# Reordering the front and the end of a fused scan-and-expert kernel: load order, who squares, where the late scans run, and the last norms

**Profile.** How to read it: one execution, slowest core, us unless ns; L and a number is a source line. 1 busy time by engine, 2 the same in 40 slices (tenths; PEclk the granted TensorE clock), 3 DMA queues, 4 the chain that set the end, 5 groups by cost and what they waited for, 6 DMA issues and landing times.

```text
span 1857.6 us, 19583 instructions; the slowest of 8 cores (1837.5 to 1857.6 us)
## 1 busy us (share of the span) xinstructions
PE 1663.9 (90%) x7537; PEld 762.3 (41%) x7678; DVE 524.4 (28%) x698; ACT 272.6 (15%) x419; POOL 159.0 (9%) x179
## 2 busy tenths in 40 slices
PE   2758287879999999999999999999999999999984
PEld 2323132334444444444444444444444444444431
DVE  1486665551032113112211311121131113112224
ACT  0234542242001000000000000000000000000314
POOL 2243223201000000000000000000000000000000
PEclk9668588889999999999999999999999999999997
DMA  8346277383433442542543354344434433643673
GB/s 139 46 65 147 107 149 123 58 215 69 86 73 69 71 88 46 96 85 46 102 79 69 68 91 71 66 90 74 86 68 79 81 68 73 131 71 66 106 214 156
DMA packets 24042, 171.33 MB, mean 92 GB/s; under 512 B 4432, under 2 KB 4560, under 8 KB 7056
## 3 DMA queue, kind: packets, MB, share of 16 engines
q0 software_dynamic: 17632, 135.01, 40.8%
q1 hardware_dynamic: 6320, 35.05, 5.4%
HBM read 288.28 MB, written 16.78 MB: 164 GB/s over the span
## 4 chain that ended last, share of the span: by engine, by line
PE 80%; DVE 7%; issue 4%; DMA 4%; ACT 3%; POOL 1%; SPq 0%; DVEq 0%; ACTq 0%; POOLq 0%
PE big L527 50%; PE big L548 25%; DVE s_xs L1108 2%; DMA s_Acols<-Acols 1%; DMA out<-s_x2eA 1%; DVE s_dBu L1099 1%; DMA s_xtB<-xtok 1%; PE big L393 1%; PE big L469 1%; PE big L397 1%; PE big L406 1%; ACT s_z4T L828 1%; ACT s_junk L1024 0%; ACT s_x2eB L982 0%; DMA s_x2eA<-x_stash 0%
## 5 line engine op out<-in xcount | busy, mean ns | idle before, releaser
L527 PE MATMUL big<-s_z4T,s_gubuf 128*128 128x512 bf16 x4514 | 1005.9, 382 | 12.8 <-ACT s_z4T L828 4.8
L527 PEld LDWEIGHTS big<-s_z4T,s_gubuf 128*128 128x128 bf16 x4608 | 453.4, 98 | 564.2 <-issue 30.2
L548 PE MATMUL big<-s_wdbuf,s_h 128*128 128x512 bf16 x2257 | 502.6, 382 | 10.9 <-DVE s_h L1195 8.3
L548 PEld LDWEIGHTS big<-s_wdbuf,s_h 128*128 128x128 bf16 x2304 | 226.7, 98 | 284.8 <-issue 17.0
L1195 DVE TENSOR_TENSOR s_h<-big,s_gs 128x512 bf16<-128x512 f32 x136 | 94.0, 692 | 818.3 <-PE big L527 796.0
L994 ACT ACTIVATE s_gs<-big 128x512 bf16<-128x512 f32 x133 | 79.3, 597 | 1193.8 <-PE big L527 1193.7
L1222 DVE TENSOR_TENSOR s_facc<-big,s_facc 128x1024 f32<-128x1024 f32 x96 | 117.6, 1225 | 217.6 <-PE big L548 217.6
L1427 POOL DMA_DIRECT2D s_gubuf<-Wgu x80 | 42.9, 537 | 890.9 <-PE big L527 890.9
L1108 DVE TENSOR_TENSOR_SCAN s_xs<-s_dA,s_state,s_dBu 128x512 f32<-128x512 f32 x36 | 51.7, 1437 | 19.2 <-POOL s_pr L1459 7.8
L1430 POOL DMA_DIRECT2D s_wdbuf<-Wdn x20 | 10.7, 536 | 492.9 <-PE big L548 483.1
L789 ACT ACTIVATE s_dA<-big,s_A 128x512 f32<-128x512 f32 x48 | 32.8, 684 | 85.8 <-PE big L454 76.0
(11 more groups left out here) (183 smaller groups left out, 582.2 us busy)
## 6 DMA issues: line engine op xcount, KB each, us to landing
s_gubuf<-Wgu POOLq DMA_DIRECT2D x80, 1024.0 KB, 8.0
s_wdbuf<-Wdn POOLq DMA_DIRECT2D x20, 2048.0 KB, 13.8
s_xcb<-xTc POOLq DMA_DIRECT2D x16, 512.0 KB, 14.2
x_stash<-s_mrA SPq DMA_DIRECT2D x6, 1024.0 KB, 4.1
s_xtA<-xtok SPq DMA_DIRECT2D x4, 1024.0 KB, 11.5
s_xtB<-xtok SPq DMA_DIRECT2D x4, 1024.0 KB, 15.3
s_x2eA<-x_stash SPq DMA_DIRECT2D x4, 1024.0 KB, 7.1
out<-s_x2eA SPq DMA_DIRECT2D x4, 1024.0 KB, 7.7
```

Source lines behind the costliest of these rows:

```text
L527: m = e.matmul(slot[q_of(n)][:, 512 * up:512 * up + 512], gubuf[L % NGR][:, 2048 * up + 128 * kk:2048 * up + 128 * kk + 128], z4T[g][:, 51 ...
L548: m = e.matmul(slot[q_of(n)][:, 512 * b:512 * b + 512], h_sb[g][:, 512 * k + 128 * (tt % 4):512 * k + 128 * (tt % 4) + 128], wdbuf[G % 2][ ...
```

**Starting point.**

| what | value |
| --- | --- |
| time, median of 3 | 1858.73 us |
| the profiled execution | 1859.42 us, its span 1857.6 us |
| TensorE busy | 1663.9 us (90%) |
| VectorE busy | 524.4 us (28%) |
| ScalarE busy | 272.6 us (15%) |
| GpSimd busy | 159.0 us (9%) |
| chain that ended last | TensorE 80%, VectorE 7%, issue 4%, DMA 4%, ScalarE 3% |
| gate and up matmuls, mean of one | 382 ns as modelled, x4514 |
| spans of the eight cores | 1837.5 to 1857.6 us |

**Reference program.**

```python
def attn(feat):                                  # feat (4, 2048, 2048)
    x = layer_norm(feat, ln_w, ln_b) @ in_proj_W.T            # 2048 -> 96 channels
    x = silu(depthwise_conv3(x) + conv_b)
    dbc = x @ x_proj_W.T                                      # 6 + 16 + 16 columns
    delta = softplus(dbc[..., :6] @ dt_proj_W.T + dt_proj_b) * 0.001
    # selective scan, 96 channels x 16 states along 2048 tokens
    #   s = exp(delta*A) * s + delta*B*x ;  y = sum(s*C) + x*D
    return y @ out_proj_W.T + feat

def ffn(x):                                      # 2048 wide
    w = sum of softmax over the top 2 of 8 router logits
    shared = (silu(x @ sh_gate.T) * (x @ sh_up.T)) @ sh_down.T    # 8192 inner
    routed = (silu(x @ r_gate.T) * (x @ r_up.T)) @ r_down.T       # 1024 inner
    return shared + routed * w

x = x + norm(attn(norm(x)))
x = x + norm(ffn(norm(x)))
```

**Modification.**

1. The sync queue loads three constants first under a semaphore of their own; of the tokens only the first quarter of chunk 0 is started at once, the others when those three constants have landed. The column sums of the weights are reduced on VectorE and then broadcast by one matmul instead of 16, and the 16 corrections of the weights are one instruction.
2. Squares of chunk 1 go from GpSimd (and one from ScalarE) to VectorE, those of chunk 2 from GpSimd to ScalarE. The guard of the sigmoid, a minimum and a plus one on GpSimd or VectorE, becomes a Relu with a bias ahead of the exponential and a bias of the logarithm, on ScalarE.
3. The token matmuls of chunk 2 run in the loop of scans of chunk 1, those of chunk 3 among the out-projections of tiles 0 to 3. The rest of the preparation of chunks 2 and 3 goes in among the first expert units, and their scans run in units 1 to 7 of pass 0, with up to four to a unit, instead of three to each of eight. Three of GpSimd's weight loads are issued earlier.
4. The sums of squares of the output norms are taken in halves. In the last pass the statistics of a tile follow the evictions of the next tile, and the last tile is shifted, finished and stored in halves.

```diff
 # --- tensor engine
-            m = e.matmul(pb[4][:, 0:96], ones128[:], Ws_f32[:, 96 * k:96 * (k + 1)], ...)   # 16 of them
+        e.wait_ge(v_wr, 1)
+        e.matmul(pb[4][:, 0:96], ones128[:], Wsum[:], start=True, stop=True).then_inc(p_cs, 1)
         e.wait_ge(k_const, 16 * NCONST)
...
+        for i in range(9):
+            ip_part(0, i)
         e.wait_ge(v_xhsq, 1)
...
+        for j in range(NJ):
+            scan_in(1, j)
+            if j >= 2:
+                y_sum(1, j - 2)
+            ip_part(2, j)
+        y_sum(1, 10)
+        y_sum(1, 11)
+        out_half(0, 0)
+        for i in range(6):
+            out_half((i + 1) // 2, (i + 1) % 2)
+            ip_part(3, 2 * i)
+            ip_part(3, 2 * i + 1)
...
+        def between(k, i):
+            if k == 0 and i == 3:
+                xproj(2)
+            elif k == 0 and i == 6:
+                dtproj(2)
+            elif k == 1 and i == 0:
+                sel_b(2)
+            elif k == 1 and (i == 5 or i == 7):
+                scan_in(2, (i - 5) // 2)
+            elif 2 <= k <= 4 and (i == 2 or i == 5 or i == 7):
+                scan_in(2, ...)
+            elif k == 3 and i == 0:
+                xproj(3)
...
         for k in range(8):
             gu_open(0, k, 0)
-            gu_mm(0, k, 0, 0, 0, 10)
-            overlap(3 * k + 1)
...
+            for i in range(8):
+                gu_mm(0, k, 0, i // 4, 4 * (i % 4), 4 * (i % 4) + 4)
+                between(k, i)
 # --- vector engine, last pass
-                if p == NP - 1 and c2 == 1:
-                    stat5(tt, tt + 1, tt - 3)
-                    bias5(tt, tt + 1, tt - 3)
-                    fin(tt, x2eB[tt - 4])
+        d_out(z, 0, 4)
+        d_out(z, 1, 4)
+        d_out(z, 0, 5)
+        stat_b(4)
+        d_out(z, 1, 5)
+        bias_b(4)
+        d_out(z, 0, 6)
+        fin(4, x2eB[0])
...
+        d_out(z, 1, 7)
+        stat_b(7)
+        bias_b(7)
+        fin(6, x2eB[2])
+        fin_half(7, 0)
+        fin_half(7, 1)
 # --- gpsimd
-        load_x(0)
+        e.dma_start(out=xq(0, 0), in_=xTc_h[0, :, 0:2048]).then_inc(d_x[0][0], 16)
+        e.wait_ge(k_in, 48)
+        load_x(0, 1)
...
-        square(1, 1)
-        square(1, 2)
-        square(2, 0)
 # --- sync queue
-        for dst, src in [(inpT_f32, inpT_h), (lnw_sb, lnw_h), (lnb_sb, lnb_h), (ones128, ones128_h), ...
+        for dst, src in [(inpT_f32, inpT_h), (lnw_sb, lnw_h), (ones128, ones128_h)]:
+            e.dma_start(out=dst, in_=src).then_inc(k_in, 16)
```

More of the change, by code:

```diff
@@ L170, in build_program @@
     x2eB = [at(f"s_x2eB{i}", (128, 2048), F32, Q0 + 8 * K * i) for i in range(4)]
[L173 to L176, removed]
+    putw = region(Q0 + 32 * K, Q0 + 48 * K)
+    xp_b = [putw(f"s_xp{i}", (96, 514), F32) for i in range(2)]
+    V_b = putw("s_V", (96, 513), F32)
     R_b = putw("s_R", (96, 512), F32)
@@ L362, in build_program, with xsq_of, sq_bank, pr_of @@
     N0R = base(2)
+    SQ_ACT = [(2, 0), (2, 1), (3, 0), (2, 2), (3, 1), (2, 3), (3, 2), (3, 3)]
     def sq_done(e, c, q):
[L365 to L372, removed]
+        if c < 2:
+            e.wait_ge(v_sq, 4 * c + q + 1)
         else:
-            e.wait_ge(a_sq, 2 + q)
+            e.wait_ge(a_sq, SQ_ACT.index((c, q)) + 1)
     def xq(c, q):
         return xcb[c % 2][:, 2048 * q:2048 * q + 2048]
-    NCONST = 12
+    def xsq_of(c, q):
+        return xsq3[q] if c == 3 else xsq[q % 2]
+    def sq_bank(c):
+        return pb[4] if c == 3 else pb[2]
+    def pr_of(m):
+        return pr_b[m % 2] if m < 12 else prC[m % 4]
+    NCONST = 9
     def ex_buf(G):
@@ L395, in ipx, with ip_s @@
             m.then_inc(p_ip, 1)
+        def ip_s(c, q):
+            if q == 0 and c:
+                e.wait_ge(a_t1, c)
             for k in range(4 * q, 4 * q + 4):
@@ L484, in out_half @@
                 e.wait_ge(v_dbu, 48)
-            if g == 0 and i >= 2:
-                e.wait_ge(v_mr, i - 1)
-            elif g == 1:
+            else:
                 e.wait_ge(v_mr, i)
@@ L579, in pe_program @@
         m.then_inc(p_h, 1)
[L581 to L585, removed]
+        for i in range(9, 12):
+            ip_part(0, i)
+        for i in range(6):
+            ip_part(1, i)
         e.wait_ge(v_c, 1)
@@ L590, in pe_program @@
         sel_b(0)
-        ipx(1, 1)
-        ips(1, 1)
-        e.wait_ge(v_wc, 1)
+        for i in range(6, 9):
+            ip_part(1, i)
         e.wait_ge(v_h, 2)
@@ new lines, in pe_program @@
+        turn(0)
+        out_half(3, 1)
+        turn(1)
+        turn(2)
+        r1(1)
+        turn(3)
+        def between(k, i):
+            if k == 0 and i == 3:
+                xproj(2)
+            elif k == 0 and i == 6:
[5 more added lines that the diff above has]
+            elif 2 <= k <= 4 and (i == 2 or i == 5 or i == 7):
+                scan_in(2, 3 * k - 4 + (0 if i == 2 else i // 2 - 1 if i == 5 else 2))
+            elif k == 3 and i == 0:
+                xproj(3)
+            elif k == 3 and i == 3:
+                dtproj(3)
+            elif k == 3 and i == 6:
+                sel_b(3)
+            elif k == 4 and i == 4:
+                sel_c(3)
+            elif k == 5 and i == 0:
+                scan_in(2, 11)
+            elif k == 5 and i >= 3 and i % 2:
+                scan_y((i - 3) // 2)
+            elif k == 6 and i % 2:
+                scan_y(3 + i // 2)
+            elif k == 7 and (i % 2 == 0 or i == 7):
+                scan_y(7 + (i + 1) // 2)
@@ L659, in pe_program, with scan_y @@
+        def scan_y(j):
+            scan_in(3, j)
+            if j >= 3:
+                y_sum(3, j - 3)
         for k in range(8):
             gu_open(0, k, 0)
-            gu_mm(0, k, 0, 0, 0, 10)
-            overlap(3 * k + 1)
[L663 to L673, removed]
-                    turn(4)
@@ L675, in pe_program @@
-        gu(1, 0, 0)
+            for i in range(8):
+                gu_mm(0, k, 0, i // 4, 4 * (i % 4), 4 * (i % 4) + 4)
+                between(k, i)
+        y_sum(3, 9)
+        y_sum(3, 10)
+        for v in range(8):
+            dn(0, v // 4, v % 4)
+            if v == 0:
+                y_sum(3, 11)
+            else:
+                out_half(4 + (v - 1) // 2, (v - 1) % 2)
+        turn(4)
+        gu_open(1, 0, 0)
+        gu_mm(1, 0, 0, 0, 0, KC)
+        out_half(7, 1)
+        gu_mm(1, 0, 0, 1, 0, KC)
@@ L889, in act_program @@
         r1(0)
-        e.wait_ge(a_r1, 1)
-        e.activation(colA(C_R1, 0, 4), colA(C_LN, 0, 4), AF.Exp, scale=-0.5).then_inc(a_r1e, 1)
         for j in range(NJ):
             decay(1, j)
-            if j == 2:
+            if j == 0:
+                square(2, 1)
+            elif j == 2:
                 square(3, 0)
             elif j == 3:
-                stat1(2)
-            elif j == 4:
+                square(2, 2)
+            elif j == 5:
                 square(3, 1)
-                stat2(2)
             elif j == 6:
-                sig_e(2)
-            elif j == 7:
-                sig_l(2)
+                square(2, 3)
+            elif j == 8:
                 square(3, 2)
-            elif j == 9:
-                ubf(2)
+            elif j == 10:
                 square(3, 3)
-            elif j == 10:
-                dbc(2)
-            elif j == 11:
-                stat1(3)
+        stat1(2)
+        stat2(2)
+        sq3(0, 0)
+        sq3(0, 1)
+        for i in range(3):
+            r3(i)
+            if i == 2:
+                turned(0)
+            sq3(i + 1, 0)
+            sq4(i)
+            sq3(i + 1, 1)
+            r4(i)
+        r3(3)
+        turned(1)
+        stat1(3)
+        sq4(3)
+        r4(3)
+        turned(2)
+        stat2(3)
+        turned(3)
+        sig_a(2)
+        sig_b(2)
+        r1(1)
+        ubf(2)
+        dbc(2)
+        silu_a(0, 0)
+        silu_b(0)
+        silu_c(0)
         soft1(2)
@@ L915, in act_program @@
         b_rows(2)
-        stat2(3)
-        sq3(0)
-        r3(0)
-        sq3(1)
-        sig_e(3)
-        sq4(0)
-        r3(1)
-        sig_l(3)
-        r4(0)
-        sq3(2)
-        ubf(3)
-        sq4(1)
-        r3(2)
+        sig_a(3)
+        sig_b(3)
+        silu_a(1, 1)
+        decay(2, 0)
+        silu_b(1)
+        decay(2, 1)
+        silu_c(1)
+        ubf(3)
+        decay(2, 2)
+        silu_a(2, 2)
+        decay(2, 3)
+        silu_b(2)
+        decay(2, 4)
+        silu_c(2)
@@ new lines, in act_program @@
+        silu_b(4)
+        decay(2, 10)
+        silu_c(4)
+        decay(2, 11)
+        for k in range(5, 8):
+            t = 3 * (k - 5) + (k == 7)
+            decay(3, t)
+            if k > 5:
+                decay(3, t + 1)
+                t += 1
+            silu_a(k, k)
+            decay(3, t + 1)
+            silu_b(k)
+            decay(3, t + 2)
+            silu_c(k)
+        decay(3, 11)
+        sq3(4, 0)
+        sq3(4, 1)
+        r3(4)
+        sq3(5, 0)
+        sq4(4)
+        sq3(5, 1)
@@ L965, in act_program @@
```

(218 more changed lines are left out.)

536 lines of the change are left out of this document (244 added, 292 removed).

**Forecast.** Expert matmuls keep TensorE at full clock from about 460 us on; gains lie before and after: 20 + 3 + 24 + 20 - 10 + 12 = 69 us, a few more allowed, forecast 1785 us, range 1752 to 1822.

**After the run.** The kernel now needs 4.7% less time.

The change made the kernel faster: 1775.6 us (median of 4 runs) against 1860.05 us for the kernel before in the same runs, and the ratio is 0.9532 with a 95% interval of 0.9447 to 0.9618. The ratio leaves out one much slower run of each kernel (1994.72 and 2035.85 us), and its interval is wide because the three runs left read 1766.6, 1767.4 and 1783.8 us, the last with a granted clock of 0.94 to 0.95 on the cores of one die against 0.96 to 0.97 on the other. The profiled execution took 1766.56 us.

A forecast was written before the change was run, and what follows sets the result against it.

The forecast's parts named there:

- The start: Before the first token matmul: tokens held behind three constants, one matmul replacing 16; token matmuls some 20 us earlier.
- The front chain: Work ahead of the first scans: squares gone from GpSimd and other work moved out of scan loops, 3 us saved.
- the first two scan stretches: Scans of chunks 0 and 1: squares off GpSimd, other work out of the loops, about 12 us saved from each.
- The first norms: Stretch before the expert tiles: the last two chunks' preparation moves among the tiles, which start some 20 us sooner.
- 10 given back among the tiles: First expert tiles: all 24 late scans still run beside them, beginning one tile later, so 10 us is lost again.
- The end: After the last matmul: a tile's statistics no longer hold up the next eviction, some 14 us remain of 26, 12 saved.
- A shorter wait at the second half's tokens: Second half's tokens: a shorter wait there was allowed a few us more, beyond the 69 us sum.
- The way in which it could end slower: Second expert tile: chunk 2's moved preparation stalls every tile and lowers the clock, about 1890 us; slower given 0.02.

**Why the prediction was right, and which terms were off.**

The forecast was 1785 us with a range of 1752 to 1822; the kernel took 1775.6. The direction and the range held, and so did most of the places; one place of the gain was counted as a loss, and four terms of the sum were mis-sized. That the total came so near is in part luck: in the two profiles the terms miss by 35 us one way and by 16 us the other.

The main cause is not one edit. Ahead of the steady expert passes TensorE waited for the other engines, and in these stretches the change saved 86 us (pass 1 gets under way at 342.3 us, before at 428.4), and 9.6 us more behind the last matmul; the passes between are about as long as they were (1403.2 and 1406.3 us). Each part put alone into the old kernel says what it is worth: the new start took 1.33% off (1834.3 us), the guards of the sigmoids (a minimum and a plus one) moved to ScalarE 1.38% (1833.5 us), the squares taken from GpSimd 0.49% (1848.9 us), the new last pass 0.46% (1851.1 us). All four together took 3.71% off (1790.4 us), the whole change 4.68%; the placing of the late work among the expert units, with the weight loads and buffers that came with it, makes the rest.

- **The start, said to be worth 20 us: 27.9 measured.** The landing of the constants was priced rightly: the chain goes on at 11.4 us where it went on at 31.5, 20 us sooner. What was left out of the sum is the work between that and the first token matmul, 18.1 us before and 10.3 after: the 5.75 us of column sums, which the prediction named and did not count, and 48 small matmuls (3.8 us) that now stand behind the first token matmuls. The new start put alone into the old kernel brought the first token matmul forward by 26.9 us and shortened the span by 26.0, so nearly all of it is kept.
- **The front chain 3 us, the first two scan stretches 24 us: 3.1 and 24.8 measured.** Right in size. Two reasons were given, GpSimd's squares and the other work moved out of the scan loops. The first holds for chunk 0 alone: its scans took 23.5 us with the squares on GpSimd and 14.7 without, and with the squares moved alone its stretch lost 8.4 of the 13.0 us. In chunk 1 the scans got no shorter (15.6 us before, 16.1 after). There the squares moved alone made the stretch 4.0 us longer, the guards moved alone made it 4.4 us shorter, and the four edits together took 2.8 off; the other 9.0 us of chunk 1, and 5.3 of chunk 0, came with the placing, as the second reason has it. In the front chain the squares moved alone saved 5.5 us, where 3 were counted and 3.1 are left in the whole change; what takes the rest back was not isolated.
- **The first norms 20 us, of which 10 given back among the tiles: 16.3 measured, and little given back.** The step that failed is "all 24 late scans must still run beside the tiles, now beginning one tile later, so I count 10 us of it as given back". The eight expert units of pass 0, beside which these scans run, lost 19.4 us instead. They were not bound by the scans: GpSimd's guard of the expert gate stood ahead of its product with C, TensorE waited 13.1 us in all for that product, and behind such a wait eleven matmuls took up to 4.66 us for 2.54. With the guards moved alone and the scans in their old places the units went from 105.2 to 84.8 us, at a granted clock of 0.95 for 0.87. What the placing gives back is 1.2 us in the units (84.6 us with the other four edits together, 85.8 with everything). The prediction gave the guard no price.
- **The end, said to be worth 12 us: 9.6 measured**, alone and in the whole: 16.4 us remain, not 14. The first eviction after the last matmul starts only 1.8 us after it (1750.48 us), behind the finish of an earlier tile on VectorE.
- **"A shorter wait at the second half's tokens": wrong in sign.** From the first down matmul of pass 0 to pass 1 the kernel now takes 83.6 us for 78.1. VectorE waits 14.6 us there for the reloaded tokens, 6.3 before, and TensorE 11.8 us for the sums that need them, 11.4 before. TensorE's idle time in this stretch grew by only 1.3 us in all; the other 4.2 are busy time (64.2 us for 60.0), at a granted clock of 0.87 for 0.91. With the other four edits and the old placing the stretch is 79.6 us, so most of the 5.5 us came with the placing; what in it lowers the clock was not isolated.
- **The way in which it could end slower** was that the moved preparation of chunk 2 stalls the units and lowers their clock. It did not: the units take 85.8 us with the moved work in them and 84.6 without it, at a granted clock of 0.96.

What was counted too low (7.9 us at the start, 25.7 at the norms and the units, about 1 at the scans and their front chain) and too high (2.4 us at the end, 10.5 at the down matmuls, where 5 were hoped for and 5.5 lost, 3.1 in the passes) makes the 92.6 us of the two profiled spans out of the 74 that were forecast. The ratio of the times says 87 us, with an interval as wide as 71 to 103.

**What to carry to other kernels.**

Price an engine by what stands in front of what in its program, not by its share of the span: GpSimd was busy 9% here, and taking one instruction of about 2 us per unit from it shortened eight units by 20 us, since a wait of TensorE stood behind it. When waits of a few microseconds interrupt TensorE, add what the granted clock loses behind each of them. And move work out of a stretch in which TensorE waits for it into one in which it does not: the stretch that the work left lost 16 us, the expert units that it went into grew by 1 us, and the down matmuls behind them by 4.

**What the runs showed of the hardware that was not expected.**

An add of one column on VectorE, 0.16 us in the kernel whose squares had left GpSimd, took 3.26 us in the same place while GpSimd squared a tile: it was not the size of VectorE's instruction that set its time, but what GpSimd had begun.

On GpSimd the guard, one input, a minimum and an add on 128x512 numbers of f32, took 1.91 to 2.16 us in the units of the kernel before, nearly twice the product of two inputs of the same size (1.15 to 1.17 us).

Constants of 0.4 to 6 KB on the sync queue needed 17 to 23 us to land while the tokens were loaded on GpSimd's queue, and 4.2 to 7.3 us when all but the first quarter of the tokens' first chunk was held back until three larger constants had landed (4.3 to 7.8 in the kernel that has the new start alone).
